# Bias loads from a second queue, weights right behind the samples, row copies between the weight casts, and wide fillers

## The chip, the cores and the metric

The kernel runs on the eight NeuronCores of one Trainium2 chip, the same program on each with its own batch row. The time is that of the slowest core in microseconds of device time. TensorE (PE in the profile) multiplies, VectorE (DVE), ScalarE (ACT) and GpSimd (POOL) compute, SyncE (SP) issues loads and stores.

## The reference

For each of 8 rows x of 750 samples with 64 channels: a convolution with 16 taps whose weights are `cos(phases) * w_real - sin(phases) * w_imag`, giving h of 735 x 64. Then two residual blocks:

```
h = h + attn(layernorm(h))    # two tanh RNN layers of 256, then a linear layer back to 64
h = h + ffn(layernorm(h))     # tree of 255 nodes: 8 levels, a score picks the way down,
                              # each visited node adds (x @ w2[node] + b2[node]) * gelu(|score|)
```

`_rnn_layer`: `pre = inp @ W_ih.T + (b_ih + b_hh)`, then `h = tanh(p_t + h @ W_hh.T)` step by step.

## The kernel before, in words

Each core holds one row, times in six tiles of 128. Numbers that need more than float16 are kept as two float16 parts (`_hi`, `_lo`). The convolution is 144 matmuls (6 tiles, 8 pairs of taps, 3 products), tiles 0 to 2 into one PSUM bank (`pairs` in the rows), tiles 3 to 5 into another (`bank`). The recurrence over 735 times is cut into 49 segments run side by side, 15 steps a pass, three passes, turns 4 to 45; layer 1 is one turn behind layer 0. Turns below 18 are rough (high parts only). Then come the output rows, the sorting of tokens by tree branch, the tree, and the way back.

Nothing here is scheduled by a tool: each engine runs its own list in the order written, with semaphores. Around the change, by engine:

- SyncE (L368 to L396) issues the phases, the taps, two parts of the samples (`x2`), three bias loads (`b_layers`, `b_hidden`, `b_rest`), three pieces of the weights (`w_f32`), then after the bias parts and the low part of `ih0` are ready it moves bias rows into `w_lo` and `bias_k`, and then loads the tree's weights, each piece after the one before.
- GpSimd (L419 to L455) fills tiles, waits for all three bias loads (L436), adds and splits the biases, fills the rows of ones in `x1b` (L449, which TensorE needs before the recurrence), and then raises the variances to the power -1/2 (L455), one half of the tiles at a time.
- VectorE (L539 to L569) makes the taps, the low parts of the samples and of `ih0`, then for each half of the tiles the statistics (L574 to L580), the centring (L585), the two parts of the normalized rows (L591, L594) and the column copy (L601).
- ScalarE (L984 to L999) makes the sine, casts the samples, casts the three weight pieces (L991), copies the two halves of the convolution out of PSUM into `xrow` (L994), then the first columns (L999).
- TensorE (L1108 to L1147) runs 66 filler matmuls, 12 more when the samples are cast, the convolution, the first transposes, the first turn, and inside that turn the second transposes (`turn_inputs(1)`, turn 4), for which it waits. The fillers (`stay_awake`, L1108 through `shared`) multiply an identity into an unused bank.

Of the kernel before, what the change touches and what calls it, by code (L numbers as in the profile page):

```python
# [17 lines left out]
ACT = mybir.ActivationFunctionType  # L18
AX = mybir.AxisListType

P = 128
CORES, SIN, CH, K = 8, 750, 64, 16
S = SIN - K + 1
H = 256
# [42 lines left out]
WSCALE = 256.0  # L67
# [31 lines left out]
AWAKE_FIRST = 66  # L99
AWAKE_X = 12  # L100
# [17 lines left out]
B_AT, BIASES = packed_at(B_SIZE)  # L118
HALF = TILES // 2
# [42 lines left out]
def tower(nc, phases, taps, x, biases, weights, w2_top, w2, b2, out):  # L162
    with ExitStack() as ctx:
# [3 lines left out]
        def sem(name):  # L167
            return ctx.enter_context(nc.semaphore(name))
# [40 lines left out]
        def bias(name):  # L209
# [111 lines left out]
            "x_high_ready imaginary_ready").split()]  # L321
        s_x = [sem(f"x_loaded{i}") for i in range(XQ)]
# [44 lines left out]
        def _(sp):  # L367
            sp.dma_start(ph[:, :], phases).then_inc(s_phases, 16)  # L368
            sp.dma_start(w_conv[:, :, :], taps).then_inc(s_taps, 16)
            for i, cols in enumerate(X_PARTS):  # L370
                sp.dma_start(x2[:, cols], x[:, cols]).then_inc(s_x[i], 16)
            sp.dma_start(b_layers[:, :], biases[0:1, 0:2 * H].rearrange("o (p j) -> (o p) j", p=P)).then_inc(s_biases, 16)
            sp.dma_start(b_hidden[:, :], biases[0:1, BIASES:].rearrange("o (p j) -> (o p) j", p=P)).then_inc(s_biases, 16)
            sp.dma_start(b_rest[:, :], biases[0:1, 2 * H:BIASES].rearrange("o (p j) -> (o p) j", p=REST_ROWS)).then_inc(
                s_biases, 16)
            for i, part in enumerate(weight_parts):
                sp.dma_start(w_f32[:, part], weights[:, part]).then_inc(s_wload[i], 16)  # L377

            sp.wait_ge(s_pool, N_POOL_EARLY)
            sp.wait_ge(s_bias_lo, 1)  # L380
            sp.wait_ge(s_whi_first, 1)
# [24 lines left out]
        def _(pool):  # L406
# [29 lines left out]
            pool.wait_ge(s_biases, 48)  # L436
            link(pool.tensor_tensor(b_layers[:, :], b_layers[:, :], b_hidden[:, :], ALU.add))

            def split_biases(full, parts):

                by = wscale[0:full.shape[0], :].broadcast_to([full.shape[0], full.shape[1]])
                pool.tensor_tensor(parts[:, 0, :], full[:, :], by, ALU.mult)
                link(pool.tensor_tensor(full[:, :], full[:, :], by, ALU.mult))
                pool.tensor_tensor(parts[:, 1, :], full[:, :], parts[:, 0, :], ALU.subtract).then_inc(s_bias_lo, 1)

            split_biases(b_layers, bp_layers)
            split_biases(b_rest, bp_rest)
# [80 lines left out]
        def _(dve):  # L528
# [54 lines left out]
            def centre(tiles):  # L583
                here = slice(tiles.start, tiles.stop)
                link(v.tensor_tensor(xn[:, here, :], xrow[:, here, :],  # L585
                                     mv[:, here, 0:1].broadcast_to([P, len(tiles), CH]), ALU.subtract))
# [11 lines left out]
            def columns_of_inputs(half):  # L598

                dve.wait_ge(s_xT, 2 * half + 1)  # L600
                v.tensor_copy(x1b[0:CH, half * HALF * P:(half + 1) * HALF * P],  # L601
                              p_x1bT[half][0:CH, 0:HALF * P]).then_inc(s_x1b, 1)
# [15 lines left out]
            centre(first_half)  # L618
            dve.wait_ge(s_hc, 2)
            statistics(2, second_half)  # L620
            rows_in_halves(1, first_half)
            centre(second_half)
            columns_of_inputs(0)
# [357 lines left out]
        def _(act):  # L981
            a = nc.scalar
            act.wait_ge(s_trig, 1)
# [8 lines left out]
            for half in range(2):  # L992
                act.wait_ge(s_conv, half + 1)
                a.activation(xrow[:, half * HALF:(half + 1) * HALF, :].rearrange("p t c -> p (t c)"),  # L994
                             p_conv[half][:, 0:HALF * CH], ACT.Copy, scale=1 / WSCALE).then_inc(s_hc, 1)
# [108 lines left out]
        def _(pe):  # L1104
# [5 lines left out]
            def stay_awake(n, bank, moving):  # L1110

                for _ in range(n):
                    shared(bank, ident_h[:, :], moving, start=True)

            pe.wait_ge(s_pool, 2)
            stay_awake(AWAKE_FIRST, banks[2][:, 0:P], ident_h[:, :])

            pe.wait_ge(s_xhi, 1)
            stay_awake(AWAKE_X, banks[2][:, 0:P], ident_h[:, :])
# [414 lines left out]
```

## Time and profile before

| | us |
|---|---|
| median of 3 runs | 144.01 (143.03 to 146.22) |
| profiled execution, its own time | 143.04 |
| its span, first to last instruction, slowest core | 141.3 |
| spans of the other cores | 138.6 to 140.3 |
| PE / DVE / ACT / POOL busy | 113.4 / 104.2 / 58.5 / 56.0 |

The profile is of one execution, on core 0, the slowest. Times in the rows are microseconds from the span's start. A row of a timeline reads: start, duration, engine, line of the kernel, operation, what it writes and reads, count, and in brackets how long the engine stood idle before it and what released it.

### The profile page before, as it was taken

Reading aid. Unit: us, or ns where it says so; the run is one execution under the profiler, and the core shown is the slowest. Engines: PE = TensorE matmul, PEld = TensorE weight load, DVE = VectorE, ACT = ScalarE, POOL = GpSimd, SP = SyncE. Lnnn points to the kernel's source line nnn. Section 1 sums busy time; section 2 is a strip of 40 time slices with the busy share of each in tenths; the row PEclk is TensorE's granted clock in tenths of the full one; section 3 lists DMA queues with packets and bytes.
Section 4 is the critical chain, followed back from the end, with each engine's and each line's share of the span. In section 5 each row is a group of like instructions: output and inputs, shape, how many; then the busy total and the mean of one; then the engine's idle time right before and its main releaser. Section 6 shows DMA issues by size and latency. Waiting matters only on the chain.

```text
span 141.3 us, 5507 instructions; the slowest of 8 cores (138.6 to 141.3 us)
## 1 busy us (share of the span) xinstructions
PE 113.4 (80%) x2234; PEld 93.4 (66%) x2234; DVE 104.2 (74%) x278; ACT 58.5 (41%) x186; POOL 56.0 (40%) x121
## 2 busy tenths in 40 slices
PE   5939129999999999887877993987999999961971
PEld 5829118998999988886433461364888799850771
DVE  3791388946877777488858969998799995379761
ACT  3442504775666655555225281934365351000000
POOL 7235089970000000021110000300998898888830
PEclk9999955999999999999999999758999999999599
DMA  5868144555444530000000000000000000000001
GB/s 75 254 147 189 18 112 144 153 141 155 137 120 107 140 115 5 5 5 0 7 0 7 0 5 0 2 0 0 5 0 0 5 0 5 0 0 0 5 0 56
DMA packets 3777, 7.48 MB, mean 53 GB/s; under 512 B 1511, under 2 KB 1960, under 8 KB 3752
## 3 DMA queue, kind: packets, MB, share of 16 engines
q1 hardware_dynamic: 3752, 7.12, 18.9%
q8 instruction: 19, 0.31, 1.0%
q14 instruction: 6, 0.05, 0.1%
HBM read 6.92 MB, written 0.20 MB: 50 GB/s over the span
## 4 chain that ended last, share of the span: by engine, by line
PE 45%; DVE 20%; POOL 13%; ACT 5%; SPq 5%; issue 5%; DMA 4%; DVEq 0%; ACTq 0%; POOLq 0%
PE pairs L1108 40%; POOL summed L519 5%; DMA early<-weights_dram 4%; POOL summed L514 4%; PE bank L1108 4%; SPq L377 3%; DVE early L870 2%; DVE total L941 2%; POOL summed L522 2%; DVE h_lo L607 2%; DVE early L938 1%; ACT h_hi L1008 1%; POOL ys L523 1%; DVE xp L707 1%; ACT w_hi L991 1%
## 5 line engine op out<-in xcount | busy, mean ns | idle before, releaser
L1108 PE MATMUL pairs<-h_hi,w_hi 128*128 128x49 f16 x492 | 34.7, 186 | 0.0
L1108 PE MATMUL pairs<-w_p,w_f 128*128 x270 | 29.2, 265 | 0.6 <-DVE w_f L888 0.6
L1008 ACT ACTIVATE h_hi<-pairs 128x98 f16<-128x98 f32 x82 | 19.9, 256 | 18.8 <-PE pairs L1108 17.9
L1108 PEld LDWEIGHTS pairs<-h_hi,w_hi 128*128 128x128 f16 x492 | 25.9, 98 | 1.3 <-issue 0.6
L1108 PEld LDWEIGHTS pairs<-w_p,w_f 128*128 128x128 f16 x270 | 23.4, 104 | 4.9 <-issue 1.3
L1108 PE MATMUL pairs<-h_hi,w_lo 128*128 128x49 f16 x324 | 25.9, 183 | 0.4 <-issue 0.4
L1108 PE MATMUL pairs<-h_lo,w_hi 128*128 128x49 f16 x324 | 23.8, 184 | 1.2 <-DVE h_lo L607 0.6
L607 DVE TENSOR_TENSOR h_lo<-h_f,h_hi 128x98 f16<-128x98 f32 x52 | 13.5, 262 | 10.0 <-ACT h_f L1010 9.6
L1108 PEld LDWEIGHTS pairs<-h_lo,w_hi 128*128 128x128 f16 x324 | 17.8, 96 | 2.4 <-DVE h_lo L607 1.2
L1108 PEld LDWEIGHTS pairs<-h_hi,w_lo 128*128 128x128 f16 x324 | 18.6, 96 | 0.8 <-issue 0.8
L490 POOL TENSOR_TENSOR rs<-rs,mhalf 128x2 f32<-128x2 f32 (+1 forms) x4 | 2.7, 674 | 37.5 <-DVE rs L698 37.5
L888 DVE TENSOR_TENSOR w_f<-xs,keep 128x1536 f16<-128x1536 f16 x15 | 16.0, 1095 | 0.7 <-ACT keep L1066 0.7
L1066 ACT ACTIVATE keep<-pairs 128x768 f16<-128x768 f32 x15 | 11.9, 806 | 7.6 <-PE pairs L1108 7.0
L1108 PE MATMUL pairs<-ones_k,bias_k 128*128 128x49 f16 x82 | 13.6, 186 | 1.1 <-DVE h_lo L607 0.8
L519 POOL TENSOR_TENSOR summed<-summed 128x256 f32<-128x256 f32 (+2 forms) x21 | 13.6, 649 | 1.6
L1010 ACT ACTIVATE h_f<-pairs 128x98 f32<-128x98 f32 x52 | 12.9, 248 | 0.0
L633 DVE SCALAR_TENSOR_TENSOR w_p<-w_f,w_p 128x256 f16<-128x256 f32 (+4 forms) x25 | 12.1, 483 | 0.6 <-ACT w_p L1047 0.4
L898 DVE TENSOR_TENSOR early<-pairs,coef 128x1024 f32<-128x1024 f32 x7 | 8.5, 1221 | 3.2 <-POOL summed L514 1.9
L1108 PE MATMUL pairs<-x1s,w_hi 128*128 128x49 f16 x82 | 10.0, 188 | 0.6 <-ACT x1s L999 0.6
L1108 PE MATMUL pairs<-x1b,w_lo 66*128 66x49 f16 x82 | 9.9, 187 | 0.0
L1108 PE MATMUL pairs<-bitsT,sel 128*128 128x384 f16 x30 | 8.4, 375 | 1.5 <-ACT keep L1066 1.2
L514 POOL TENSOR_TENSOR summed<-early 128x512 f32<-128x512 f32 x7 | 8.8, 1264 | 0.5
(210 smaller groups left out, 237.2 us busy)
## 6 DMA issues: line engine op xcount, KB each, us to landing
w_f<-w_dram SPq DMA_DIRECT2D x4, 512.0 KB, 3.9
w_f<-w_dram SPq DMA_DIRECT2D x4, 480.0 KB, 3.9
early<-taps_dram SPq DMA_DIRECT2D x1, 512.0 KB, 4.7
early<-weights_dram SPq DMA_DIRECT2D x1, 512.0 KB, 6.2
early<-x_dram SPq DMA_DIRECT2D x1, 414.0 KB, 5.8
early<-weights_dram SPq DMA_DIRECT2D x1, 384.0 KB, 7.5
w2t_f<-w_top_dram SPq DMA_DIRECT2D x2, 192.0 KB, 3.9
early<-x_dram SPq DMA_DIRECT2D x1, 311.0 KB, 6.3
```

The lines of the kernel that those rows point to most:

```text
L377: sp.dma_start(w_f32[:, part], weights[:, part]).then_inc(s_wload[i], 16)
L514: pool.tensor_tensor(summed[:, :, :], weighed[:, i % 2, 0:half, :], weighed[:, i % 2, half:, :], ALU.add).then_inc(s_halved, 1)
L519: link(pool.tensor_tensor(summed[:, 0:half, :], summed[:, 0:half, :], summed[:, half:2 * half, :], ALU.add))
L522: link(pool.tensor_tensor(summed[:, 0, :], summed[:, 0, :], y_bias[:, i, :], ALU.add))
L607: return v.tensor_tensor(h_lo[l][:, :, to:to + SEG], full, h_hi[l][:, :, to:to + SEG], ALU.subtract)
L633: return v.scalar_tensor_tensor(parts[:, :, 1, :], full, WSCALE, parts[:, :, 0, :], ALU.mult, ALU.subtract)
L888: v.tensor_tensor(x_mask[:, c % 2, 2 * q:2 * q + 2, :, :], xs[:, :, c * CSLOTS:(c + 1) * CSLOTS].unsqueeze(1).broadcast_to([P, 2, 2, CSLOTS]),
L898: v.tensor_tensor(weighed[:, i % 2, :, :], p_y[i % 2][:, :].rearrange("p (s c) -> p s c", c=CH), coef[:, i, :].unsqueeze(2).broadcast_to([ ...
L1008: a.activation(h_hi[l][:, :, to:to + SEG], z, ACT.Tanh, scale=1 / WSCALE).then_inc(hi_ready, 1)
L1010: a.activation(full, z, ACT.Tanh, scale=1 / WSCALE).then_inc(full_ready, 1)
L1066: a.activation(keep[:, n % KEEPS, :, :], p_bits[bits_bank(n)[0]][:, :, 0:CSLOTS], ACT.Copy).then_inc(s_keep, 1)
L1108: return mm(z, w, x, start=start, stop=True, skip_group_check=True)
```

## The change

Two of the three bias loads are issued by ScalarE, ahead of its other work. SyncE issues the weights right behind the samples and the third bias load behind the weights; its row moves no longer wait for the low part of `ih0`. GpSimd waits for two loads before the first split and for the third before the second. VectorE makes the first half's two-part rows before the second half's statistics. ScalarE copies each half of the convolution after one weight cast. The fillers are 16 and 3 matmuls of 512 columns.

```diff
-AWAKE_FIRST = 66
-AWAKE_X = 12
+AWAKE_FIRST = 16
+AWAKE_X = 3
...
             for i, cols in enumerate(X_PARTS):
                 sp.dma_start(x2[:, cols], x[:, cols]).then_inc(s_x[i], 16)
-            sp.dma_start(b_layers[:, :], biases[0:1, 0:2 * H].rearrange("o (p j) -> (o p) j", p=P)).then_inc(s_biases, 16)
-            sp.dma_start(b_hidden[:, :], biases[0:1, BIASES:].rearrange("o (p j) -> (o p) j", p=P)).then_inc(s_biases, 16)
-            sp.dma_start(b_rest[:, :], biases[0:1, 2 * H:BIASES].rearrange("o (p j) -> (o p) j", p=REST_ROWS)).then_inc(
-                s_biases, 16)
             for i, part in enumerate(weight_parts):
                 sp.dma_start(w_f32[:, part], weights[:, part]).then_inc(s_wload[i], 16)
+            sp.dma_start(b_rest[:, :], biases[0:1, 2 * H:BIASES].rearrange("o (p j) -> (o p) j", p=REST_ROWS)).then_inc(
+                s_biases_rest, 16)
...
             sp.wait_ge(s_bias_lo, 1)
-            sp.wait_ge(s_whi_first, 1)
...
-            pool.wait_ge(s_biases, 48)
+            pool.wait_ge(s_biases, 32)
...
             split_biases(b_layers, bp_layers)
+            pool.wait_ge(s_biases_rest, 16)
             split_biases(b_rest, bp_rest)
...
             centre(first_half)
+            rows_in_halves(1, first_half)
             dve.wait_ge(s_hc, 2)
             statistics(2, second_half)
-            rows_in_halves(1, first_half)
+            columns_of_inputs(0)
             centre(second_half)
-            columns_of_inputs(0)
...
+            act.dma_start(b_layers[:, :], biases[0:1, 0:2 * H].rearrange("o (p j) -> (o p) j", p=P)).then_inc(s_biases, 16)
+            act.dma_start(b_hidden[:, :], biases[0:1, BIASES:].rearrange("o (p j) -> (o p) j", p=P)).then_inc(s_biases, 16)
...
-            for half in range(2):
-                act.wait_ge(s_conv, half + 1)
-                a.activation(xrow[:, half * HALF:(half + 1) * HALF, :].rearrange("p t c -> p (t c)"),
-                             p_conv[half][:, 0:HALF * CH], ACT.Copy, scale=1 / WSCALE).then_inc(s_hc, 1)
+                if i < 2:
+                    act.wait_ge(s_conv, i + 1)
+                    a.activation(xrow[:, i * HALF:(i + 1) * HALF, :].rearrange("p t c -> p (t c)"),
+                                 p_conv[i][:, 0:HALF * CH], ACT.Copy, scale=1 / WSCALE).then_inc(s_hc, 1)
...
+            def stay_awake_wide(n):
+                stay_awake(n, banks[2].rearrange("p (a b) -> p a b", b=P), ident_h[:, :].unsqueeze(1).broadcast_to([P, 4, P]))
+
...
-            stay_awake(AWAKE_FIRST, banks[2][:, 0:P], ident_h[:, :])
+            stay_awake_wide(AWAKE_FIRST)
...
-            stay_awake(AWAKE_X, banks[2][:, 0:P], ident_h[:, :])
+            stay_awake_wide(AWAKE_X)
```

ScalarE before, from the casts of the samples (`x_p`) to the first columns (`x1s`):

```order
L988 ACTIVATE x_p<-early 128x622
L991 ACTIVATE w_hi<-early 128x768
L991 ACTIVATE w_hi<-early 128x1024
L991 ACTIVATE w_hi<-early 128x391
L994 ACTIVATE xrow<-pairs 128x192
L994 ACTIVATE xrow<-bank 128x192
L999 ACTIVATE x1s<-pairs 128x384
```

The same place in the changed kernel:

```order
L989 ACTIVATE x_p<-early 128x622
L992 ACTIVATE w_hi<-early 128x768
L995 ACTIVATE xrow<-pairs 128x192
L992 ACTIVATE w_hi<-early 128x1024
L995 ACTIVATE xrow<-bank 128x192
L992 ACTIVATE w_hi<-early 128x391
L1000 ACTIVATE x1s<-pairs 128x384
```

The first copy of rows (`xrow`) stands behind one cast instead of three, the second behind two.

VectorE before, from the first half's statistics to the second half's rows:

```order
L574 BN_STATS stats<-xrow 128x6 x3
L577 BN_AGGR mv<-stats 128x2 x3
L580 TENSOR_SCALAR rs<-mv 128x3
L585 TENSOR_TENSOR xn<-xrow,mv 128x192
L574 BN_STATS stats<-xrow 128x6 x3
L577 BN_AGGR mv<-stats 128x2 x3
L580 TENSOR_SCALAR rs<-mv 128x3
L591 TENSOR_TENSOR xp<-xn,rs 128x3x64
L594 SCALAR_TENSOR_TENSOR xp<-xn,rs,xp 128x64 x3
L585 TENSOR_TENSOR xn<-xrow,mv 128x192
L601 COPY x1b<-pairs 64x384
L591 TENSOR_TENSOR xp<-xn,rs 128x3x64
```

The same place in the changed kernel:

```order
L573 BN_STATS stats<-xrow 128x6 x3
L576 BN_AGGR mv<-stats 128x2 x3
L579 TENSOR_SCALAR rs<-mv 128x3
L584 TENSOR_TENSOR xn<-xrow,mv 128x192
L590 TENSOR_TENSOR xp<-xn,rs 128x3x64
L593 SCALAR_TENSOR_TENSOR xp<-xn,rs,xp 128x64 x3
L573 BN_STATS stats<-xrow 128x6 x3
L576 BN_AGGR mv<-stats 128x2 x3
L579 TENSOR_SCALAR rs<-mv 128x3
L600 COPY x1b<-pairs 64x384
L584 TENSOR_TENSOR xn<-xrow,mv 128x192
L590 TENSOR_TENSOR xp<-xn,rs 128x3x64
```

The first half's rows (`xp`) moved ahead of the second half's statistics, and its column copy (`x1b`) ahead of the second centring.

SyncE's loads in the changed kernel, from the samples to the first row move:

```order
L372 DMA early<-x_dram 128x828
L372 DMA early<-x_dram 128x622
L374 DMA early<-weights_dram 128x768
L374 DMA early<-weights_dram 128x1024
L374 DMA early<-weights_dram 128x391
L375 DMA b_rest<-biases_dram 109x3
L381 DMA w_lo<-bp_layers 1x64x4
```

The weights (`early<-weights_dram`) are its fifth to seventh load, where they were the eighth to tenth, and the third bias load is the eighth.

## Rows read from the trace of the kernel before

**Rows 1.** Chain of waits, core 0, start: start us, us, what.

```profile
8.29 6.24 DMA early<-weights_dram
14.55 1.48 ACT w_hi L991 x2
16.28 0.49 DVE stats L574 x3
...
19.93 0.53 PE pairs L1147 x3
...
22.90 8.07 PE pairs L1108 x220
```

**Rows 2.** Spans and mean granted clock of the cores.

```profile
core 0: 141.3 us, clock 0.939
...
core 3: 140.3 us, clock 0.925
```

**Rows 3.** SyncE: timeline; weight issues (ns min/median/max); issues with KB and us to landing.

```profile
1.72 0.91 SPq L371 DMA_DIRECT2D early<-x_dram  x2
2.67 0.43 SPq L372 DMA_DIRECT2D b_layers<-biases_dram  x1
...
L377 SPq DMA_DIRECT2D early<-weights_dram x3: 429/432/3973, 4.3 to 8.8; - x3
...
early<-weights_dram SPq DMA_DIRECT2D x1, 384.0 KB, 7.5
...
early<-x_dram SPq DMA_DIRECT2D x1, 311.0 KB, 6.3
early<-weights_dram SPq DMA_DIRECT2D x1, 195.5 KB, 6.3
```

**Rows 4.** Timeline of TensorE, core 0.

```profile
1.60 5.26 PE L1108 MATMUL pairs<-ident_h 128*128 128x128 f16 x66 [1.60 <-POOL ident_h L420]
...
10.28 0.19 PE L1131 MATMUL pairs<-wc_p,x_p 128*128 128x64 f16 x1 [0.91 <-DVE x_p L559]
...
12.40 0.19 PE L1131 MATMUL bank<-wc_p,x_p 128*128 128x64 f16 x1
...
16.86 0.19 PE L1132 MATMUL bank<-wc_p,x_p 128*128 128x64 f16 x1 [2.35 <-issue]
...
21.95 0.53 PE L1147 MATMUL bank<-ident_h,xp 128*64 128x128 f16 x3
```

**Rows 5.** The stop: core 4's waits (us, times, longest); core 0's DMA, 14.5 to 15.0.

```profile
PE bank L1132 <- issue: 0.7, 1, 0.7
...
q8 instruction: 1, 0.02, 12.1%
```

**Rows 6.** Timelines of ScalarE (second copy of rows) and VectorE, core 0.

```profile
17.21 0.33 ACT L994 ACTIVATE xrow<-bank 128x192 f32<-128x192 f32 x1 [0.96 <-PE bank L1133]
...
20.84 0.34 DVE L591 TENSOR_TENSOR xp<-xn,rs 128x192 f16<-128x192 f32 x1
```

**Rows 7.** Timeline of GpSimd, core 0.

```profile
9.32 0.88 POOL L437 TENSOR_TENSOR b_layers<-b_layers,b_hidden 128x4 f32<-128x4 f32 x1 [5.03 <-DMA b_rest<-biases_dram]
...
11.29 0.20 POOL L442 TENSOR_TENSOR bp_rest<-b_rest,wscale 109x3 f16<-109x3 f32 x1
...
11.98 0.76 POOL L449 MEMSET x1b<- 2x798 f16 x1
17.45 0.99 POOL L455 TENSOR_TENSOR rs<-rs,mhalf 128x3 f32<-128x3 f32 x1 [4.71 <-DVE rs L580]
18.85 1.03 POOL L455 TENSOR_TENSOR rs<-rs,mhalf 128x3 f32<-128x3 f32 x1 [0.41 <-DVE rs L580]
```

**Rows 8.** Timeline of TensorE, core 0: later fillers, already 512 columns wide.

```profile
74.94 1.24 PE L1108 MATMUL pairs<-w_hi,ident_h 128*128 128x512 f16 x5
```

**Rows 9.** Stretches, core 0: length, busy time of each engine, granted clock, DMA share, GB/s.

```profile
21.00:25.00 4.00, 3.53 (x65) 3.13 (x66) 3.35 (x9) 1.95 (x8) 3.85 (x3) 0.50 0.53 146
25.00:28.00 3.00, 3.00 (x95) 2.84 (x92) 2.97 (x4) 2.02 (x11) 2.81 (x4) 0.99 0.57 173
```

More of the change, by code:

```diff
@@ L321, in tower @@
             "x_high_ready imaginary_ready").split()]
+        s_biases_rest = sem("biases_rest_loaded")
         s_x = [sem(f"x_loaded{i}") for i in range(XQ)]
```

## The prediction, made before the changed kernel had run

> **What bounds the kernel now.** I read the chain of waits first, over the stretch before the recurrence [rows 1]. It runs through the loads: 6.24 us of waiting for the weights, both late weight casts on ScalarE (14.55 to 16.03), then VectorE's statistics (16.28), the transposes (19.93), and only at 22.90 does TensorE run without a stop. So the start is late for data that the statistics do not use: ScalarE's queue holds the copy of the convolved rows behind all three weight casts. Next the spans [rows 2]: core 0 is the slowest, by 1.0 us over core 3, so its start is the one to follow. Then the queues one by one. SyncE's eighth load, the first weight piece, was held 3.97 us at its issue, where its neighbours take 0.43; it landed 7.5 us after 4.3, the second piece at 14.5, the third 6.3 us after 8.8, at 15.1. The samples' second part, issued at 2.2, landed at 8.5 [rows 3]. TensorE starts the convolution at 10.28 and changes bank at 12.40, after half of its 144 matmuls, 29 ns apart; then it stands still for 2.35 us before the last five, with "issue" as the reason [rows 4]. Core 4 has a stop at the same matmul, 0.7 us long. Within the stop the core's instruction queue carries one packet of 0.02 MB [rows 5]: code is being fetched, behind the weights. Last ScalarE, VectorE and GpSimd [rows 6, 7], for durations and for what GpSimd's queue holds.
>
> **The copies between the casts (core 0).** The first half of the convolution ends at 12.40 + 0.16 = 12.56. The second copy began 0.04 after its last matmul (16.86 + 4 x 0.03 + 0.19 = 17.17, copy at 17.21) and took 0.33, so the first would end at 12.93 and statistics begin at 12.96, not 16.28. From there I shift measured pieces: 1.17 from statistics to GpSimd's power (16.28 to 17.45), so 14.13; the power 0.99, 15.12; 1.11 from there through the two-part rows to the transposes (20.84 to 21.95), 16.23 instead of 19.93. Ahead of the second copy stands the second weight cast. With the second piece landing as late as before and even both casts in front it would start at 16.03, end 0.13 after it is wanted: nothing, since that piece comes sooner.
>
> **The first half's rows ahead of the second half's statistics.** This move has a second side: the second statistics start only when the first rows are done, at 16.2. 16.2 + 1.17 + 1.03 for the second power is 18.4, with column copy and centring in its shadow; 1.11 more is 19.5. In its first turn already, TensorE stands at the second transposes, in program order, and gets them at 19.5; before, at 21.95. The first turn starts 3.7 us sooner (as the transposes do), but some 1.3 of it is spent standing there. **Gain 2.4 us.**
>
> **The fillers.** 66 of 128 columns are 8448 columns, 16 of 512 are 8192. Five of 512 take 1.24 us late in the kernel [rows 8], 0.215 each after the first's latency; 16 take 3.6 us at full clock and twice that at half, ending between 5.2 and 8.8. Before they ended at 6.86, and the convolution waits for VectorE until 10.28: nothing on the path. What moves is the place in the code. 59 matmuls fewer, each with its weight load, are 118 instructions. The stop came after 78 + 139 matmuls; a stop at a fixed count of instructions comes 59 later, 54 past the convolution, whose second half then ends at 14.5. That is part of the 2.4: had it ended at 17.17 as before, second statistics would start at 17.54 instead of 16.2, 1.3 later. The stop itself, if it comes again in the recurrence, costs 0 to 2.35; I take 0, as the next 220 matmuls of the chain had none.
>
> The Trainium skill ("Runtime: NRT & Kernel Launch", section "Instruction fetch mechanics") says that code comes in 16 KiB blocks of 256 instructions and that crossing into the next is "mostly hidden". The packet's size agrees with the trace; "hidden" does not for this place, with 0.7 and 2.35 us. By the page fewer instructions would bring nothing, and the gain be 1.1 us instead of 2.4.
>
> **Bias loads and weights.** Two loads of 2 KB go to ScalarE's queue, whose engine has nothing to do but wait for the sine's argument: two issues of about 0.43, hidden. They run beside the taps and could hold the convolution's start by 0 to 0.4 (an issue's length); I take 0, since 2 KB are little beside the samples' 311. SyncE issues the weights from 2.7 on, as fifth to seventh load. Seven passed before and the eighth was held, so I take it that they pass. Then no hole follows the samples. From 8.5 the weights need, at the rate of the last two pieces (707 KB in 15.1 - 11.8 = 3.3 us), 5.1 us, until 13.6; at the rate of the samples (a load of 311 KB about 1 us), 3.5, until 12.0.
>
> The third bias load is behind them, and GpSimd's queue waits for it. From 11.29 to 12.74 it splits and fills the rows of ones, 1.45 us [rows 7], and the first operation after a wait takes some 0.5 more (0.88 at 9.32); all that stands ahead of its first power. The load lands 0.2 behind the weights, 12.2 to 13.8; I take 13.2, nearer the later end because those are the same transfers. GpSimd is free at 15.15 and the power wanted it at 14.13. **Cost 1.0 us** (0 to 1.6), inherited by both halves. SyncE's four row moves are issued once the eighth load is, about 8.7 if it is held as long as before: with four issues and the longest landing seen, 7.5, they are there by 17.9, about when the first turn wants them. Moves of 1 KB should not need that: 0. The tree's weights follow about 2 us sooner, as does VectorE's need of them.
>
> **The clock.** TensorE was granted 0.50 from 21 to 25 us and 0.99 in the next 3; 18.4 matmuls a busy us against 31.7 [rows 9]. It had stood for 2.35 us and again from 17.17 to 19.93. Now it stands from 14.5 to about 17.3 and again before 20.5, less in all. At 31.7 the 65 would need 2.05 us and not 3.53, but a turn also waits for ScalarE; I allow 0.6 if it never falls. Falling as long with more turns inside may lose 0.3. I take **0.2**.
>
> **Sum.** 2.4 - 1.0 + 0.2 = 1.6 us off core 0. Core 3 need gain only 0.6 to stay below it. The profiled execution took 143.04 with a span of 141.3: 141.4. The median of the runs, 144.01, lies 1.0 above it: 142.4. Between the two I forecast **141.8 us**.
>
> **Rivals.**
> - *GpSimd holds the rows until the last bias load is there (slower than before).* If the first weight piece is held again, because the limit is on rows or bytes in flight and not on seven loads, the third lands at 15.1, the bias load at 15.3, GpSimd is free at 17.25, 3.1 late: 2.4 - 3.1 = 0.7 slower, 143.7 by the profiled execution, 144.7 by the median. It decides from a landing at 14.6 on. For it: the hold ended when the samples had nearly landed. Against: three more loads had passed with the same samples in flight. Chance 0.15.
> - *The fetch goes on costing in the recurrence*, where TensorE runs without a pause beside the loads of the tree's weights: a stop of 1 to 2 us, 143.3. Against: [rows 1], 220 matmuls without one. Chance 0.2.
> - *The start is worth more.* The last bias load comes by 12.2 and the clock stays up: 2.4 + 0.6 = 3.0, 140.0 to 141.0. Chance 0.27.
> - *Crossing a block of code costs nothing by itself*, and the stop stays with the convolution for another reason: 1.6 - 1.3 = 0.3, 143.2. The page named above speaks for it, too. Chance 0.05.
>
> **Numbers.** My own case has 0.33. The range, 140.2 to 144.0, takes in the bounds of the bias landing, the rivals two and four, and the nearer halves of the others. 2%, about what a measurement of this kernel can tell from no change, is 2.9 us, so faster is below 141.1: the third rival and the low end of my case, 0.33. Slower is above 146.9: held weights and a long stop together, 0.04. Within: 0.63.
>
> **What would show it.** Right: the first copy of rows near 12.6, ahead of the second cast; weights landed by 13.6; no stop in the convolution; second transposes between 19.5 and 21; GpSimd's first power released by its own queue. Wrong: a weight issue of over 1 us; GpSimd's wait for the last bias load ending after 14.6; the convolution's start after 10.7; an "issue" wait of over 1 us between 20 and 65.

## The result, and the profile after

The changed kernel is slightly slower: 145.12 us (median of 20 runs, 144.40 to 146.90) against 144.73 (20 runs, 143.03 to 149.31); the ratio is 1.0064, 95% interval 1.0034 to 1.0095. That is inside the 2% below which the prediction counts no change, but clear of 1. The forecast was 141.8, range 140.2 to 144.0: wrong in time and in sign.

The time is that of the slowest of eight cores and scatters by 1 us from run to run. The mean of the eight spans, averaged over runs, scatters less; I call it the **mean span** and give it with its standard error (every ± below is one). In some executions one die's four cores are over 1% slower than the other's at a lower clock, or the program is over 1.5% slower than its fastest; ratios and mean spans leave these out, and in the experiments rest on 3 to 10 runs of each kernel, but for the last.

Before: 140.15 ± 0.05 (67 runs, all taken beside the five groups of experiments). After: 141.05 ± 0.11 (22 runs, those of a repetition among them), 0.9 longer. The repetition alone, beside its own runs of before, gives 0.53 ± 0.15: groups were run on different chips, and 0.4 us can lie between them.

The profiled execution of the changed kernel took 146.9 us, the longest of its 20; the page is of core 6. By core (span, mean granted clock), core 6 being the worst and core 3 the best:

```profile
core 0: 142.3 us, clock 0.940
core 2: 144.6 us, clock 0.929
core 3: 138.6 us, clock 0.938
core 6: 145.1 us, clock 0.905
```

From the page: the queues (packets, MB, share of 16 engines' time), the chain that ended last, and landings (KB, us from issue). q10 is ScalarE's queue.

```profile
q1 hardware_dynamic: 3464, 7.12, 18.5%
q10 hardware_dynamic: 288, 0.00, 0.1%
PE 46%; DVE 22%; POOL 14%; issue 6%; DMA 5%; ACT 3%; DVEq 0%; SPq 0%; ACTq 0%; POOLq 0%
early<-taps_dram SPq DMA_DIRECT2D x1, 512.0 KB, 7.0
early<-x_dram SPq DMA_DIRECT2D x1, 311.0 KB, 10.0
```

The two bias loads carry 4 KB, but in 288 packets: 256 of 16 bytes and 32 of 4. The taps took 7.0 us to land and the samples' second part 10.0; on the same core before it was 5.4 and 6.8. The timeline shows what hangs on the taps. Core 6 before, VectorE's first use of them (start, length, operation, in brackets the idle time ahead of it and what ended it):

```profile
6.75 1.23 DVE L550 TENSOR_TENSOR early<-early,trig 128x1024 f32<-128x1024 f32 x1 [1.24 <-DMA early<-taps_dram]
```

Core 6 after, through VectorE, ScalarE, GpSimd and TensorE:

```profile
8.37 1.23 DVE L549 TENSOR_TENSOR early<-early,trig 128x1024 f32<-128x1024 f32 x1 [2.83 <-DMA early<-taps_dram]
12.17 0.72 ACT L989 ACTIVATE x_p<-early 128x622 f16<-128x622 f32 x1 [1.44 <-DMA early<-x_dram]
12.61 0.21 PE L1135 MATMUL pairs<-wc_p,x_p 128*128 128x64 f16 x1 [1.00 <-DVE x_p L558]
16.09 0.33 ACT L995 ACTIVATE xrow<-pairs 128x192 f32<-128x192 f32 x1 [2.08 <-PE pairs L1137]
17.63 0.99 POOL L454 TENSOR_TENSOR rs<-rs,mhalf 128x3 f32<-128x3 f32 x1 [2.75 <-DVE rs L579]
19.85 0.35 PE L1151 MATMUL pairs<-ident_h,xp 128*64 128x128 f16 x3 [1.70 <-DVE xp L593]
23.07 0.53 PE L1151 MATMUL bank<-ident_h,xp 128*64 128x128 f16 x3 [1.50 <-DVE xp L593]
```

Over the eight cores of one profile each (mean): the taps are used at 6.46 before and 7.61 after, the convolution starts at 10.68 and 11.86, the first transposes at 19.41 and 18.89, the second transposes at 21.34 and 22.12. So the part behind the convolution's start did get shorter (10.66 to 10.26), and the part ahead of it grew by 1.2. GpSimd stood idle for 2.75 us ahead of its first power, and for 0.33 to 3.70 on the other cores: the wait for the third bias load, which I had priced at 1.0, cost nothing. On core 6 the clock fell as well. Windows of TensorE (busy us and matmuls, granted clock, DMA share, GB/s), after:

```profile
10.00:12.00 2.00, 0.82 (x3) 0.96 0.89 289
12.00:14.00 2.00, 1.39 (x27) 0.50 0.44 138
14.00:16.00 2.00, 2.00 (x53) 0.69 0.10 8
16.00:18.00 2.00, 2.00 (x74) 1.00 0.50 110
```

TensorE had no work for 3.90 us, ran 0.82 us of fillers, and then the granted clock was 0.50, the lower of its two levels. 27 matmuls took 1.39 busy us at that level, and 74 took 2.00 at full clock. The convolution lasted 5.54 us, where it took 4.38 on the core whose clock held and that had no stop (core 3). Six of the eight cores had a stretch at half clock that reached into the convolution; in the kernel before, one had.

A second loss lies in the recurrence. Core 1 after, TensorE:

```profile
38.19 0.18 PE L1109 MATMUL pairs<-x1s,w_hi 128*128 128x49 f16 x1 [0.50 <-issue]
43.02 0.18 PE L1109 MATMUL pairs<-x1s,w_hi 128*128 128x49 f16 x1 [1.10 <-issue]
```

They stand 256 TensorE instructions apart (matmuls and weight loads counted). The stop that the convolution had before lies a multiple of 256 ahead of them, to within four instructions. Added up around every 256th instruction of the recurrence (what exceeds 0.12 us), a core lost 0.67 us in the profile of before and 2.24 after; that it is code being fetched is argued from this spacing and from [rows 5], not tested.

### The profile page after: what moved, and what is told of

Read it like the earlier page. It is cut to its first block, busy times and chain, and to the rows that moved or that the text cites. A ratio compares the mean times of both kernels' runs of the same rounds, so it can differ in the third digit from the quotient of the medians.

```text
span 145.1 us, 5389 instructions; the slowest of 8 cores (138.6 to 145.1 us)
## 1 busy us (share of the span) xinstructions
PE 116.0 (80%) x2175; PEld 93.1 (64%) x2175; DVE 103.1 (71%) x278; ACT 58.5 (40%) x186; POOL 56.3 (39%) x121
## 4 chain that ended last, share of the span: by engine, by line
PE 46%; DVE 22%; POOL 14%; issue 6%; DMA 5%; ACT 3%; DVEq 0%; SPq 0%; ACTq 0%; POOLq 0%
PE pairs L1109 40%; POOL summed L518 5%; DMA early<-taps_dram 5%; POOL summed L513 4%; PE bank L1109 3%; DVE early L869 2%; DVE total L940 2%; POOL summed L521 2%; DVE h_lo L606 1%; POOL rs L454 1%; DVE early L937 1%; POOL ys L522 1%; ACT h_hi L1009 1%; DVE xp L593 1%; POOL ys L523 1%
## 5 line engine op out<-in xcount | busy, mean ns | idle before, releaser
L1109 PE MATMUL pairs<-h_hi,w_hi 128*128 128x49 f16 x492 | 35.6, 191 | 0.0
L1109 PEld LDWEIGHTS pairs<-h_hi,w_hi 128*128 128x128 f16 x492 | 26.9, 101 | 0.5
L1109 PE MATMUL pairs<-h_hi,w_lo 128*128 128x49 f16 x324 | 26.4, 186 | 0.1
L606 DVE TENSOR_TENSOR h_lo<-h_f,h_hi 128x98 f16<-128x98 f32 x52 | 13.5, 262 | 13.4 <-ACT h_f L1011 13.1
L1109 PEld LDWEIGHTS pairs<-h_lo,w_hi 128*128 128x128 f16 x324 | 18.4, 98 | 2.4 <-DVE h_lo L606 1.0
L1109 PEld LDWEIGHTS pairs<-h_hi,w_lo 128*128 128x128 f16 x324 | 19.1, 97 | 0.2 <-issue 0.2
L1067 ACT ACTIVATE keep<-pairs 128x768 f16<-128x768 f32 x15 | 11.9, 806 | 7.3 <-PE pairs L1109 6.8
L1109 PE MATMUL pairs<-x1b,w_lo 66*128 66x49 f16 x82 | 10.5, 192 | 0.2 <-issue 0.2
L1109 PE MATMUL pairs<-ident_h 128*128 128x512 f16 x19 | 6.1, 483 | 5.5 <-ACT x_p L989 3.9
```

The costliest lines, as they stand in the source:

```text
L606: return v.tensor_tensor(h_lo[l][:, :, to:to + SEG], full, h_hi[l][:, :, to:to + SEG], ALU.subtract)
L1067: a.activation(keep[:, n % KEEPS, :, :], p_bits[bits_bank(n)[0]][:, :, 0:CSLOTS], ACT.Copy).then_inc(s_keep, 1)
L1109: return mm(z, w, x, start=start, stop=True, skip_group_check=True)
```

## The experiments

In what follows, "landed" is the time at which VectorE first uses the taps, "convolution" its start, and "second" the start of the second transposes, each the mean over the eight cores of one profile. Before, they are 6.46, 10.68 and 21.34.

**First: each part alone, and the change without its bias queue.** In the kernel before, only this:

```
-  sp.dma_start(b_layers ...)      +  act.dma_start(b_layers ...)   # ahead of the Sin
-  sp.dma_start(b_hidden ...)      +  act.dma_start(b_hidden ...)
```

> The kernel before, with one edit of the change: the loads of b_layers and b_hidden are issued by ScalarE's queue ahead of its Sin, all else as before. Theory one (their 16-byte packets, drawn from a second queue, take turns with those of taps and samples and hold them back): VectorE's first use of the taps, at 6.06 us on core 0 before, comes about 1 us later, the convolution with it, and the kernel takes 0.5 to 1.1 us more (ratio 1.004 to 1.008). Theory two (it was the weights put directly behind the samples that held them back): here the weights keep their distance, the taps come at 6.1 to 6.8 as before, and since the weights' issue gains two places the time is the same or up to 0.5 us less (0.997 to 1.000).

Landed 7.33, convolution 11.57, second 21.82; mean span 140.53 ± 0.24, ratio 1.004 (0.9987 to 1.0093). The delay of 0.9 is there with the weights where they were; the second transposes, and the time, show 0.4 to 0.5 of it. The stop inside the convolution, 1.4 in the median before, was gone as well (0.00 on five cores, 0.15, 0.15 and 0.56 on the others), with TensorE's code unchanged. And the weights' casts were done sooner. Core 0, ScalarE:

```profile
11.69 1.48 ACT L991 ACTIVATE w_hi<-early 128x1024 f16<-128x1024 f32 x2 [0.44 <-DMA early<-weights_dram]
15.08 0.33 ACT L994 ACTIVATE xrow<-pairs 128x192 f32<-128x192 f32 x1 [1.92 <-PE pairs L1133]
```

The casts end at 13.2 where they ended at 16.03 [rows 1], so here the copy waits for the convolution, and no longer for the weights.

Both order edits, alone:

> The kernel before, with the two edits of order alone: ScalarE copies each half of the convolution between the casts of the weights, and VectorE writes the first half's rows ahead of the second half's statistics. If these do what the change's trace suggests (from convolution start to second transposes 9.5 us on core 0 in place of 11.7, of which the missing stop inside the convolution is 1 to 2), the kernel gains 0.7 to 1.2 us (ratio 0.992 to 0.995). If the gain of the change came from the missing stop alone, the ratio is 1.000 within 0.002.

Second 20.62; ratio 0.9883 (0.9829 to 0.9937), mean span 139.78 ± 0.17: 0.4 ± 0.2 less. A stop of 0.4 to 1.2 us was left on six cores.

The fillers alone (66 and 12 of 128 columns to 16 and 3 of 512):

> The kernel before, with the fillers alone changed: 16 and 3 matmuls of 512 columns in place of 66 and 12 of 128. Theory (fetch): the 59 matmuls fewer take the stop out of the convolution, the second transposes start 0.7 to 1.5 us earlier on the cores that had the stop, and the kernel gains 0.5 to 1.5 us (0.990 to 0.997). Rival (the fillers are what went wrong in the change): the granted clock falls inside the convolution on several cores, as in the change, and the kernel gets 0.5 to 1 us slower (1.003 to 1.007).

Ratio 0.9972 (0.9926 to 1.0017), mean span 140.06 ± 0.12: 0.1 ± 0.13 less, so nothing that shows, and my expectation missed. The stop had gone on all eight cores. Why that bought nothing is seen on core 6, ScalarE:

```profile
14.41 1.48 ACT L991 ACTIVATE w_hi<-early 128x1024 f16<-128x1024 f32 x2 [1.09 <-DMA early<-weights_dram]
15.79 0.31 ACT L994 ACTIVATE xrow<-pairs 128x192 f32<-128x192 f32 x1
```

TensorE's last matmul of the convolution began at 14.23, but the copy stands behind casts that wait for weights. The stop was covered by the same wait that the copies' move takes away.

The change with the bias loads put back:

```
   for cols in X_PARTS: sp.dma_start(x2 ...)
+  sp.dma_start(b_layers ...); sp.dma_start(b_hidden ...)    # and not on act
   for part in weight_parts: sp.dma_start(w_f32 ...)
```

> The changed kernel with b_layers and b_hidden loaded by SyncE's queue again, behind the samples and ahead of the weights; b_rest stays behind the weights, and order and fillers stay as changed. Theory one (the bias loads beside the taps cost the landing): taps back at 6.1 to 6.8 us, convolution starts 1 us earlier than in the change and at full clock, and the kernel is 1.5 to 2.5 us faster than before (ratio 0.983 to 0.990 against the kernel before, where the change stood at 1.006). Theory two (weights behind the samples cost it): little comes back, ratio 1.002 to 1.006.

Landed 6.33, convolution 10.54, second 20.48; ratio 0.9864 (0.9784 to 0.9943). With a later repetition the mean span is 139.28 ± 0.20, 0.9 ± 0.2 under before and 1.8 ± 0.2 under the change (1.5 when each is set against the runs of before beside it). So the queue of two bias loads turned a gain into a loss. By what it delays the landing, the next experiments ask.

**Second: bytes, packets, or the queue.** To the kernel just described an extra load of the same 4 KB by ScalarE's queue is added, into a tile that nobody reads, once in pieces of 16 bytes and once in two rows:

```
+  act.dma_start(b_extra[:, 0:4], biases[... "(p j) -> p j", p=128])   # small; and b_hidden's
+  act.dma_start(b_extra[0:1, 0:512], biases[0:1, 0:512])              # flat;  and b_hidden's
```

> The best kernel so far (change with the bias loads back on SyncE's queue, ratio 0.986) with the same 4 KB of biases loaded once more by ScalarE's queue at 0.8 us, in pieces of 16 bytes, 256 of them, into a tile that nobody reads. Nothing waits for them but the kernel's last wait. Theory one: the taps come 0.8 to 1.2 us later and the ratio goes back to 1.001 to 1.008. Theory two (it is not the load, but something that waits for the biases): the ratio stays at 0.984 to 0.989.

> As the run with the extra loads of 16-byte pieces, but the same 4 KB go in two rows of 2 KB to one partition: as many bytes, as many instructions on ScalarE's queue, a few packets in place of 256. If the small packets are what costs, the taps come at 5.8 to 7.2 us and the ratio is 0.984 to 0.990; if a second queue at all costs (whatever it carries), it is 1.001 to 1.008 as with the small ones.

Landed 7.20 and 6.42. Core 4 in both, the small pieces first (the queue's packets and MB, VectorE, and the GB/s in 40 slices from 0 to 9 us):

```profile
q10 hardware_dynamic: 288, 0.00, 0.1%
8.05 1.23 DVE L554 TENSOR_TENSOR early<-early,trig 128x1024 f32<-128x1024 f32 x1 [2.54 <-DMA early<-taps_dram]
GB/s 0 0 0 0 0 0 0 0 20 8 0 18 127 127 18 18 18 0 0 0 237 329 329 292 289 192 262 283 250 257 324 232 261 273 200 189 292 272 247 301
```

```profile
q10 hardware_dynamic: 4, 0.00, 0.0%
6.62 1.23 DVE L554 TENSOR_TENSOR early<-early,trig 128x1024 f32<-128x1024 f32 x1 [1.10 <-DMA early<-taps_dram]
GB/s 0 0 0 0 0 0 0 9 17 2 9 18 91 146 36 18 237 127 18 200 346 346 255 241 217 275 348 294 383 361 332 302 251 236 185 163 202 237 154 211
```

As many bytes and as many instructions; what differs is 288 packets against 4, and the taps came 1.4 us apart. In the small case the transfers nearly stand still from the 15th to the 20th slice (3.15 to 4.5 us), in the flat one only in three of these. In the records the last 16-byte packet of each core starts 0.15 to 0.5 us after the last packet of the taps (changed kernel: 0.17 on six cores, 0.29 and 0.93 on two): the small load is spread over the whole of the large one, though each of its packets takes 9 ns. Why nothing much moves from 3.15 to 4.5 us, the records don't show. The mean span is 140.15 ± 0.39 with the small pieces and 139.30 ± 0.13 with the flat ones, a difference of 0.85 ± 0.41; the flat load costs nothing against the kernel without an extra load (139.28 ± 0.20). The ratios are 1.0135 (0.994 to 1.033) and 1.0002 (0.9932 to 1.0073), too wide to decide alone and above what I expected of both. In this group ratios rest on only five runs of before, whose mean span, 139.53 ± 0.17, is 0.6 under that of all 67; mean spans are compared with the 67. It is the load cut small beside the taps that costs, not a second queue as such. Size of packet, their number and the 128 partitions that they go to changed together here, and are not told apart.

This bears on what the Trainium skill ("Trainium Kernel Development and Optimization", section "Key Constraints") says: loads of several queues run on the same 16 DMA engines and interleave, and issuing from several engines saves only the sequencer's time of issue. The trace agrees that they interleave, and puts a price on it: an issue took 0.4 us on either engine, while the other queue's landing moved by 0.8.

The change with its bias loads issued behind ScalarE's sine, at 5.8 us:

> The changed kernel, but ScalarE issues its two bias loads behind its Sin, at about 5.8 us, when most of the taps have landed, in place of 0.8 us. Theory one (each 16-byte packet of the second queue takes a turn from the large ones that are under way at the time): the taps are back at 5.8 to 7.2 us (median 6.4), but the samples, under way from 5 to 8 us, now share with them and come up to 0.5 us later than with the biases on SyncE's queue, while ScalarE's issue and table load push its first cast back by nothing to 0.5 us; ratio 0.986 to 0.995. If the harm of the second queue does not depend on when it is used, the ratio stays at 1.006.

Landed 6.38: when used late, the queue leaves the taps alone. But second is 21.51, the mean span 140.79 ± 0.30 and the ratio 1.0147 (1.0033 to 1.0261): my expectation missed. Core 4, GpSimd and VectorE:

```profile
13.10 0.20 POOL L435 TENSOR_TENSOR b_layers<-b_layers,b_hidden 128x4 f32<-128x4 f32 x1 [8.80 <-DMA b_hidden<-biases_dram]
15.52 0.88 POOL L454 TENSOR_TENSOR rs<-rs,mhalf 128x3 f32<-128x3 f32 x1
16.50 0.36 DVE L590 TENSOR_TENSOR xp<-xn,rs 128x192 f16<-128x192 f32 x1 [1.94 <-POOL rs L454]
```

The biases landed at 13.1, and GpSimd's power came straight behind its own queue, without idle time. This is the wait of the prediction's first rival, in another kernel: VectorE waits 1.94 us here and 2.37 to 2.80 on five other cores; on the two where GpSimd is free it waits 0.84.

All bias loads behind the weights, on SyncE's queue:

> The kernel before, with the weights' three loads moved directly behind the samples and all three bias loads behind them, everything still on SyncE's queue. Theory one (only a second queue beside the taps costs): the taps come at 5.8 to 7.2 us, median near the 6.4 of before, the weights some 0.3 to 0.8 us earlier, and the time is unchanged to 0.5 us less (0.996 to 1.001). Theory two (weights directly behind the samples hold taps and samples back): the taps come 0.5 us or more later and the ratio is over 1.003.

Landed 6.41, so weights directly behind the samples do not delay the taps; second 20.88, earlier than before. Yet the mean span is 140.65 ± 0.10, 0.5 more, and the ratio 1.0149 (1.0036 to 1.0262). The stops in the recurrence came to 2.09 us a core. My expectation missed.

**Third: the change again, and between.** Once more the change; the kernel before with both new orders, the new fillers and its own loads; the change with the bias loads put back and more fillers (20 and 6); and the change with b_rest left ahead of the weights.

> The changed kernel itself, run once more, to see whether its second loss is there again: in its first profile TensorE lost 2.2 us per core in stops inside the recurrence (35 to 48 us), against 0.7 before. If that belongs to the kernel, the stops come to 1.8 to 2.6 us per core again, taps at a median near 7.4 us, and the mean span of the cores 0.7 to 1.2 us over that of before. If it was chance in one profile, the stops are near 1 us and only the 0.5 to 0.8 us from the late taps are left.

> The kernel before with the order edits and the fillers, but all its loads as before. Order alone gave 0.988, fillers alone 0.997. If all that was wrong with the change is in its loads: 0.983 to 0.990, taps at a median of 6.4 us and second transposes at 20.0 to 20.6. If the weights placed directly behind the samples are worth something by themselves, it is 0.3 to 0.8 us slower than the kernel with the bias loads put back on SyncE's queue ahead of them (0.986), which lets the weights go first by one load only, so the two should be alike within 0.3 us.

> The best kernel so far (bias loads back on SyncE's queue ahead of the weights, order and fillers as changed) with 20 and 6 fillers of 512 columns in place of 16 and 3. In its profile three of eight cores ran their convolution at half clock for 3.4 us or so after a gap of 1 to 2 us between the first fillers' end and the samples. If more fillers close that gap, the clock holds on all cores, their copies come near 12.5 us in place of 14.5, and the mean over the cores gains 0.3 to 0.8 us. If not (the gap is after the fillers, or they hold the convolution back), nothing to 0.5 us is lost.

> The change except for one of its edits: the load of b_rest stays ahead of the weights (its wait on GpSimd with it), so the weights' issue waits for one load more; the two bias loads stay with ScalarE's queue. In the kernels with the weights directly behind the samples (the change, the one with all biases behind the weights, the one with the late issue) TensorE's stops in the recurrence came to 2.1 to 2.3 us, in the others to 0.7 to 1.4. If that place of the weights is the reason, the stops are 0.9 to 1.4 us here and the mean span lies 0.3 to 0.8 us under that of the change; if it is not, stops and span are those of the change within 0.3.

| | landed | second | stops in the recurrence | mean span | ratio |
|---|---|---|---|---|---|
| change again | 7.30 | 21.83 | 1.55 | 140.76 ± 0.13 | 1.0012 (0.9969 to 1.0055) |
| orders, fillers, old loads | 6.60 | 20.63 | 1.85 | 139.80 ± 0.14 | 0.9964 (0.992 to 1.0008) |
| more fillers | 6.40 | 20.25 | 1.84 | 139.82 ± 0.12 | 0.9929 (0.9885 to 0.9974) |
| b_rest ahead | 7.13 | 21.71 | 1.48 | 140.44 ± 0.16 | 1.0003 (0.995 to 1.0055) |

The second and fourth rows differ in the queue of two bias loads alone: 0.64 ± 0.21 us. The stops do not go with the place of the weights, as I had supposed: 1.85 in a kernel with the old loads, 1.55 in the change. They are in every profile, 0.7 to 2.3 us in the mean of the cores, and one profile can't rank kernels by them. With more fillers no core fell to half clock in its convolution, and the first copies came at 12.5 to 13.9 on all eight. But two kernels with the fillers of before (all biases behind the weights, and the copies alone below) had no such core in their profile either. The second transposes came 0.2 earlier than with 16 and 3 fillers (20.48); the mean span was 0.54 ± 0.23 longer, not shorter, and my expectation missed. So did the one for the kernel with its old loads, 0.52 ± 0.24 longer where I had expected no more than 0.3 between the two.

Late taps go with a low clock, but are not all of it. In the profiles of the kernels with a small load beside the taps, 27 of 40 cores with wide fillers and 5 of 8 with narrow ones were below full clock in the first 2 us of their convolution. In the others it was 19 of 64 with 16 and 3 wide fillers and 5 of 40 with narrow ones. So the wide fillers may have a part in it; that is not shown.

**Fourth: where the rest of the 2.4 us went.** The change with its biases on SyncE again; the same with VectorE's old order (the edit below); and the first with the old fillers, VectorE's order as changed:

```
-  rows_in_halves(1, first_half)
   dve.wait_ge(s_hc, 2)
   statistics(2, second_half)
-  columns_of_inputs(0)
+  rows_in_halves(1, first_half)
   centre(second_half)
+  columns_of_inputs(0)
```

> The fastest kernel so far once more (the change with its two bias loads on SyncE's queue, behind the samples and ahead of the weights), as the base of the two beside it. If its first result was no accident: 0.985 to 0.993 against the kernel before, mean span of a core 0.6 to 1.0 us under that of before, taps at a median of 6.3 to 6.6 us.

> The fastest kernel with VectorE's order as it was before the change (second half's statistics ahead of the first half's rows), ScalarE's copies still between the casts. By the rows of the fastest kernel the first transposes then come 0.8 to 1.1 us later, and the second ones 0.2 us earlier to 0.5 us later, 1.9 us behind the first. If the recurrence is paced by the second half, the mean span is the same within 0.2 us or 0.2 us shorter; if by the first half, it is 0.6 to 1.0 us longer.

> The fastest kernel with 66 and 12 fillers of 128 columns as before the change. If the stop inside the convolution costs on top of the order, the convolution stands still for 0.4 to 1.1 us again on most cores, the second transposes come 0.2 to 0.6 us later and the mean span grows by that. If the stop is covered (the copies wait for weights and VectorE anyway), the mean span is the same within 0.2 us.

Ratios 0.9899 (0.9842 to 0.9956), 0.9836 (0.9745 to 0.9926) and 0.9887 (0.9821 to 0.9953). The old fillers cost nothing here; but in that profile the stop in the convolution was 0.43 us at most and 0.11 in the mean, so this says little of what a stop would cost. With VectorE's old order the first transposes come later and the second ones earlier. TensorE on core 0 with the new order, then with the old one (a repetition of the same kernel):

```profile
16.25 0.35 PE L1151 MATMUL pairs<-ident_h,xp 128*64 128x128 f16 x3 [1.69 <-DVE xp L595]
19.47 0.53 PE L1151 MATMUL bank<-ident_h,xp 128*64 128x128 f16 x3 [1.49 <-DVE xp L595]
```

```profile
17.36 0.35 PE L1151 MATMUL pairs<-ident_h,xp 128*64 128x128 f16 x3 [2.66 <-DVE xp L595]
19.20 0.53 PE L1151 MATMUL bank<-ident_h,xp 128*64 128x128 f16 x3
```

3.2 us apart against 1.8, and so on every core of every profile: 3.2 to 3.3 with the new order, 1.8 to 2.0 with the old. From the convolution's start to the second transposes it is 9.9 and 9.6 us in the two profiles of the kernel with the new order, 9.3 and 9.4 in two with the old. VectorE shows why, new order first:

```profile
15.12 0.36 DVE L592 TENSOR_TENSOR xp<-xn,rs 128x192 f16<-128x192 f32 x1 [0.84 <-POOL rs L456]
16.11 0.47 DVE L575 BATCH_NORM_STATS2 stats<-xrow 128x6 f32<-128x64 f32 x3
18.35 0.36 DVE L592 TENSOR_TENSOR xp<-xn,rs 128x192 f16<-128x192 f32 x1 [0.56 <-POOL rs L456]
```

```profile
15.16 0.48 DVE L575 BATCH_NORM_STATS2 stats<-xrow 128x6 f32<-128x64 f32 x3 [0.47 <-ACT xrow L995]
16.23 0.36 DVE L592 TENSOR_TENSOR xp<-xn,rs 128x192 f16<-128x192 f32 x1
18.09 0.34 DVE L592 TENSOR_TENSOR xp<-xn,rs 128x192 f16<-128x192 f32 x1
```

In the new order VectorE idles 0.84 for GpSimd's first power and 0.56 for the second. In the old one the second statistics fill the first wait, and the second power runs behind VectorE's work: neither is a wait any more.

**Fifth: does it hold alone.**

> The fastest kernel once more: ScalarE's copies between the casts, fillers of 512 columns, the two bias loads on SyncE's queue ahead of the weights, and VectorE's order as before the change. Expected: mean span of a core 1.2 to 1.9 us under that of before, ratio 0.980 to 0.990, second transposes at a mean of 19.6 to 20.2 us.

> The kernel before with ScalarE's copies between the casts and nothing else. With VectorE's new order as well the kernel gained 0.4 us in the mean span of a core. If VectorE's new order is a loss by itself, this one gains 0.8 to 1.6 us (ratio 0.983 to 0.992) and its second transposes come 1.8 to 1.9 us behind the first, at a mean of 19.6 to 20.4 us; if the two orders only work together, it gains less than 0.4 us.

> The changed kernel with VectorE's order as before the change, its bias loads still on ScalarE's queue. If VectorE's order is worth the same there as in the fastest kernel, the mean span of a core is 0.6 to 1.0 us under that of the change (which stood 0.5 to 0.9 us over before), so within 0.4 us of before, ratio 0.996 to 1.002. If the late taps hide it, the change's 1.001 to 1.006 stays.

The first of these repeats the kernel with VectorE's old order and the biases on SyncE, the fastest by mean span. It came to 0.9914 (0.9867 to 0.9962), just above what I expected; over both groups its mean span is 138.82 ± 0.16, 1.3 under before and 2.2 under the change. It beats both kernels. Against the same kernel with VectorE's new order it is 0.46 ± 0.26 shorter, which is less than two standard errors, and the time of the slowest core doesn't show it (ratios 0.984 and 0.991 against 0.986 and 0.990). The copies alone gave 0.9974 (0.9929 to 1.0018), mean span 139.98 ± 0.14, and with VectorE's new order 139.78 ± 0.17: there the new order is not a loss, and the gain of 0.8 to 1.6 that I expected missed. In that kernel the stop in the convolution is still there (mean 0.9) and the second copy comes 2.1 to 3.6 us behind the first, where the fastest kernel has 1.5 to 2.4; statistics placed ahead of the first rows then wait for it. So the order seems right or wrong by when the second copy arrives; no experiment moved that copy alone. Of the change with the old order only one of seven executions counts (ratio 1.0186, 1.0117 to 1.0256; median of the seven 146.26): it does not show the gain, and for that kernel the point is open.

## Why the prediction was wrong, step by step

- *Bias loads beside the taps, 0 to 0.4, taken as 0.* The step that failed and turned the sign. I weighed the loads by their bytes, "little beside the samples' 311", and never asked for packets, though b_layers is cut to 16 bytes a partition. The landing moved by 0.5 to 1.15 us; in time it cost 0.4 ± 0.24 with the rest of before, 0.64 ± 0.21 with orders and fillers, and 1.5 to 1.8 ± 0.2 in the change. No end of the range allowed for it. The two profiles of the change and the two of the kernel with the loads put back differ by 1.65 us at the second transposes (21.98 against 20.33): 1.1 are there when the convolution starts, 0.5 are added behind it, where the clock was down on six of eight cores in both, against three and one.
- *Gain 2.4 from copies and VectorE's order.* Mechanism right, size wrong. The first copy came at 2.3 us behind the start of the convolution where the clock held, and no stop was in the convolution. On core 0 of the kernel with the biases on SyncE the two transposes came at 16.25 and 19.47, where I had added up 16.23 and 19.5. But in the mean of the cores, with the bias loads on SyncE, the second ones moved by 0.7 to 1.2 only, and the time by 0.4 to 0.9. I had worked on core 0, whose stop was 2.35 us where the mean of the eight is 1.24, and whose clock then held: I followed the slowest core of one execution as if its bad luck belonged to the kernel. And I never asked what VectorE's old order would give once the copies had moved: the two waits for GpSimd were in my sum, but not that the old order fills them, which is worth 0.46 ± 0.26 there.
- *The fillers: no stop in the convolution, worth 1.3 of the 2.4.* That the stop leaves the convolution was right: with the new fillers it was 0.07 us at most on every core. Its worth is not shown: removing it alone brought 0.1 ± 0.13, since the copy waited for the weights' casts, and on top of the copies' move the kernels with wide (139.28 ± 0.20) and narrow fillers (139.13 ± 0.30) are alike, the second with hardly a stop. The stop moves with the loads too: with TensorE's code as before, its mean over the cores was 0.1 to 1.2 us in the profiles of six kernels. The Trainium skill ("Runtime: NRT & Kernel Launch", section "Instruction fetch mechanics") calls crossing a block "mostly hidden", and by that fewer instructions bring nothing. They did bring nothing, but the trace does not agree on the reason: the stop is there, 1.24 us in the mean of the cores before, and was covered by the wait for the weights.
- *b_rest behind the weights, cost 1.0.* It cost nothing: b_rest landed at 12.3, 13.4 and 12.8 (cores 0, 3 and 6), about the 13.2 taken, but the power started at 15.48, 15.18 and 17.63, released by VectorE, since everything ahead was late. In the kernel with the biases on SyncE, where core 0 starts it at 14.03 and 14.24, GpSimd had stood idle for 0.24 and 0.70: nearly a cost, but none. There b_rest landed at 12.3 and 11.9, near the early end of the 12.2 to 13.8, and of the 0.5 for the first operation after the wait at most 0.2 came.
- *The weights pass unheld.* They did not: the three issues took 2.0 to 4.1 us on the eight cores, 3.09 on core 0, in place of 4.0 to 4.9 before and of the 1.3 of three free ones. One of them took 1.63 us on core 0, over the 1 us that I had named as a sign of being wrong. The convolution's start at 11.42 there was another, as it came after 10.7, and so was the "issue" wait of 1.10 us on core 1.
- *The clock, gain 0.2.* It went the other way, at a place that I had not looked at: on six cores it was down in the convolution. On core 6 late samples had left TensorE idle for 3.9 us.
- *The rivals.* The one that ended on the slower side, GpSimd holding the rows, isn't what happened, but it appeared where the biases came late, with 1.1 us of extra wait on core 4 (1.94 against 0.84). Stops like those of the second rival did happen (2.24 and 1.55 us in two profiles of the change), though other kernels have 0.7 to 2.3 as well, so they can't be shown to be the change's own cost.
- *The base.* 141.8 and the gain of 1.6 rest on a before of 143.4, between one profiled execution and the median of three runs. All 20 runs put it at 144.73: 1.3 us of the 3.3 by which the forecast missed belong to that.

Open: why weights placed directly behind the samples cost 0.5 us (all biases behind them, ±0.1) and 0.6 ± 0.19 (change against b_rest ahead; 0.3 ± 0.2 by the runs taken side by side), while the kernel with two bias loads between them was 0.5 ± 0.24 faster than the one with all three.

## What to carry to other kernels

Price a load by its packets as well as its bytes: two loads of 2 KB in pieces of 16 bytes, on a second queue, moved the landing of 512 KB on the first by 0.8 us. Keep such loads on the same queue, behind what is urgent, or in long rows. When a copy is moved forward, price the order of the engine behind it again: put work into the waits for another engine, and ask whether finishing the first half early costs the second. And take the size of an irregular stop from all cores, not from the slowest.

## What the hardware showed that I had not expected

- Packets of 16 bytes took 9 ns each in the records, yet a queue with 256 of them finished only with the neighbouring queue's 128 packets of 4096 bytes, 0.15 to 1 us behind the last. Those came 0.8 us later than beside a load of as many bytes in four packets.
- TensorE stops at places 256 instructions apart were in every kernel of this study, up to 2.2 us each in the recurrence, and add up to 0.7 to 2.3 us in the mean of the cores of a profile. Where they are long differs between cores and between two profiles of one kernel.
- On core 6, TensorE had no work for 3.90 us and then 0.82 us of fillers, and the granted clock was 0.50 from about 12 to 15 us.
